# Attention scores on TensorE: two float32r parts and three products in quarters of the partitions, in place of three bf16 parts and six products in halves

## The chip, the cores and the metric

The kernel is one program on one core of a Trainium2 chip. The metric is the device time of one execution in microseconds (us). TensorE (PE) does the matrix products, VectorE (DVE), ScalarE (ACT) and GpSimd (POOL) the rest of the arithmetic, and SyncE (SP) issues most of the DMAs. Each engine runs its own instructions in their written order and waits for the others by semaphores.

## The reference, cut to what matters

The input x is 16 sequences of 512 tokens with 128 features. Each sequence is normalised and then goes through attention with 16 heads of 8 features, and through a layer of 16 experts of which each takes 32 tokens a sequence.

```python
xn = _layernorm(x, axis=-1)
qkv = (xn @ Wqkv + bqkv).reshape(B, L, 3, H, Hd)      # H = 16, Hd = 8
q, k = apply_rope(q, k)                               # q*cos + rotate_half(q)*sin
scores = jnp.einsum('bhqd,bhkd->bhqk', q, k) / math.sqrt(Hd)
probs = jax.nn.softmax(scores, axis=-1)
out = jnp.einsum('bhqk,bhkd->bhqd', probs, v)
attention = out.transpose(0, 2, 1, 3).reshape(B, L, D) @ Wout + bout
router_logits = jax.nn.silu(xn @ router_w1) @ router_w2
expert_weights, token_indices = jax.lax.top_k(softmax over tokens, 32)
expert_out = (silu(xg @ w1) * (xg @ w2)) @ w3         # for each expert
x = x + attention + combine(token_indices, expert_out * expert_weights)
```

The scores of a head contract over 8 features only, and they have to be as good as float32.

## The kernel before, in words

**Prologue.** `route_body` runs once for each of the 16 sequences: DVE computes statistics (L812 to L826), POOL the normalised rows (L987, L981), PE the transposes and the router's products, ACT copies. Within rows 5 to 7 POOL also splits q and k of sequence 0 (`split_qk`, L993). Then come the top 32 tokens of each expert (DVE) and twelve steps of maxima in advance (`LEAD = 12`).

**Parts.** `split_qk` takes q or k of a sequence, multiplied by the rotary table (`full`, L1003), and makes three bf16 parts of it: high (L1006), the rest (L1008), middle (L1010), low (L1012). `store_parts` (L326) writes six copies to DRAM in the order of `Q_PARTS` and `K_PARTS`, and `fill_stacks` (L339) reads them back so that one head's six copies of 8 features lie in 48 partitions. Two heads lie side by side, one from partition 0 and one from partition 64 (`HALF`). One product over 48 rows is so the sum of six products of parts. `SLOTS = 3` sequences are held.

**The main loop** has 16 sequences of 16 steps, and a step has four tiles (j = 0 to 3). In each, PE computes one score tile for the maximum (`score_for_max`, L536, queries on the partitions), of the step 12 ahead, and one for the exponential (`score_for_exp`, L549, keys on the partitions). DVE reduces the first to row maxima (L845), ACT takes the exponential of the second (L787). Each has three PSUM banks: tile n of the maxima waits for the reduce of n - 3, and the same holds for the exponentials. After j = 1 PE multiplies the probabilities of two steps earlier by v (`times_v`, L561: four column tiles of 32, float32), into one bank, and after each fourth such product ACT copies the bank out (`save_oT`, L741) before the next begins. After j = 3 stands one task of `TASK_AT`: the projections of q, k (L514) and v (L519), the experts' products (L628, L635, L641), the output projection (L569) or a transpose of maxima (L526). Steps 0, 8 and 15 have none. All tasks share the bank `misc`, so each waits until ACT or DVE has read the one before it. "value" waits for "gate" to go through ACT (`th`, L769) and DVE (`gated`, L943).

**The maxima** of eight steps (a chunk) are transposed (step 4 "c0", step 12 "c1"), ACT and DVE split them into two bf16 parts (L721, L850), and SP writes these as rows 48 and 49 of `q_stack`, against two rows of ones in `k_stack` (`move_cmax`, L402, four DMAs a chunk). So the product over 50 rows is the score minus its maximum. The first score for the exponential of step 0 or 8 waits for these DMAs (L544). The rows of ones come from DRAM by two DMAs at the start (`set_one_rows`, L356).

**Row groups.** Which half a tile lies in alternates with j: `head` gives the exponential's tile half j % 2, `score_tile` gives the maximum's tile the other one. Four score matmuls stand between two full-array operations of PE; in what follows they are called a group of scores.

SP's order within a sequence is: the last of the four copies of outputs, denominators, weights, `xT`, `move_cmax`, `store_oT`, `store_rden`, `spread_rden`, `store_parts` and `fill_stacks` of the sequence two ahead, `store_oT`, `move_cmax`, `store_oT`.

## Time and profile before

| what | value |
|---|---|
| time, median of 3 runs | 950.28 us (949.04 to 950.67) |
| the profiled execution's own time | 954.89 us |
| its span in the profile | 953.1 us |
| PE busy | 829.9 us (87%) |
| DVE busy | 753.3 us (79%) |
| ACT busy | 674.3 us (71%) |
| POOL busy | 460.8 us (48%) |
| mean granted TensorE clock | 0.939 |

The profile is of one execution. "Busy" joins an engine's instructions as the profiler records them. A busy PE is not a PE at its peak, since matmuls are pipelined and their ends are modelled: the distance from one start to the next says more. From about 165 us to 890 us the loop repeats every 48 us, at the full clock. A timeline row gives the start, the duration of the merged instructions, the engine, the line, what is written and read with its shape, the count, and in brackets the idle time before it with what ended it.

### The profile page before, as it was taken

The numbers are of one execution on the slowest core, as the hardware profiler recorded it, in microseconds if no ns is written. First come the engines' busy times: TensorE is split into PE (matmuls) and PEld (weight loads), VectorE is DVE, ScalarE is ACT, GpSimd is POOL, SyncE is SP. The second block draws the span as 40 slices with busy tenths as digits, with TensorE's granted clock in tenths as the row PEclk, the third lists the DMA queues.
The fourth block names the chain that finished last, engine by engine and source line by source line (L and its number), as shares of the span: only waits on it lengthen the run. The fifth ranks groups of instructions, "written<-read, shape, count | busy, mean of one in ns | idle before, by whom it ended". The sixth has DMA issues, their size and how long they took to land.

```text
span 953.1 us, 14918 instructions
## 1 busy us (share of the span) xinstructions
PE 829.9 (87%) x5034; PEld 239.5 (25%) x5034; DVE 753.3 (79%) x1394; ACT 674.3 (71%) x1322; POOL 460.8 (48%) x443
## 2 busy tenths in 40 slices
PE   5766494999999999999999999999999999999870
PEld 2221010222223232322222322232223232323220
DVE  5435498898989898989898989898989898999400
ACT  1323103888888888888888888888888888888860
POOL 7977212436463636363636373727273637233232
PEclk9878555999999999999999999999999999999995
DMA  5598460435656565555555556565646464631222
GB/s 160 156 313 221 117 160 13 109 55 139 93 141 92 142 90 143 91 137 96 136 98 130 102 123 109 126 106 124 109 111 124 92 130 97 124 71 21 42 28 40
DMA packets 99869, 107.47 MB, mean 113 GB/s; under 512 B 18565, under 2 KB 84614, under 8 KB 96646
## 3 DMA queue, kind: packets, MB, share of 16 engines
q1 hardware_dynamic: 79570, 93.41, 40.4%
q0 software_dynamic: 19712, 12.59, 11.4%
q8 instruction: 40, 0.66, 0.3%
q10 hardware_dynamic: 512, 0.53, 0.2%
q14 instruction: 35, 0.29, 0.1%
HBM read 58.24 MB, written 51.90 MB: 116 GB/s over the span
## 4 chain that ended last, share of the span: by engine, by line
PE 59%; DVE 21%; ACT 6%; POOL 5%; issue 4%; DMA 3%; SPq 0%; POOLq 0%; ACTq 0%; DVEq 0%
PE psum L561 19%; DVE mx L845 16%; PE psum L536 14%; PE psum L549 6%; PE psum L635 6%; PE psum L514 4%; PE psum L641 4%; ACT probsT L787 4%; POOL probsT L981 3%; DVE gated L943 2%; PE psum L569 2%; PE psum L519 2%; ACT th L769 2%; DMA logits_dram<-lg 1%; POOL rstd L987 1%
## 5 line engine op out<-in xcount | busy, mean ns | idle before, releaser
L845 DVE TENSOR_REDUCE mx<-psum 128x1 f32<-128x512 f32 x1024 | 644.0, 682 | 73.0 <-PE psum L536 72.7
L787 ACT ACTIVATE probsT<-psum 128x512 f32<-128x512 f32 x1024 | 565.5, 600 | 130.0 <-PE psum L549 126.2
L536 PE MATMUL psum<-k_stack,q_stack 48*128 48x512 bf16 x1024 | 337.5, 396 | 24.3 <-DVE mx L845 20.2
L549 PE MATMUL psum<-q_stack,k_stack 50*128 50x512 bf16 x1024 | 318.8, 386 | 1.3 <-ACT probsT L787 1.2
L561 PE MATMUL psum<-probsT,v_ones 128*32 128x512 f32 x2048 | 273.6, 606 | 4.8 <-ACT oT L741 3.0
L536 PEld LDWEIGHTS psum<-k_stack,q_stack 48*128 48x128 bf16 x1024 | 70.3, 94 | 384.5 <-DVE mx L845 367.7
L1030 POOL DMA_INDIRECT out_dram<-ys,idx_all x64 | 101.4, 1584 | 19.2 <-issue 14.6
L1044 POOL TENSOR_TENSOR att_sum<-att,bout_bv 128x512 f32<-128x512 f32 x16 | 20.3, 1268 | 151.4 <-ACT att L746 151.4
L635 PE MATMUL psum<-xe,w 128*128 128x512 f32 x128 | 72.0, 645 | 5.6 <-DVE gated L943 3.4
L1018 POOL DMA_INDIRECT xg<-xn_rows,idx_all x64 | 62.5, 976 | 19.8 <-issue 19.8
L1040 POOL TENSOR_TENSOR onorm<-num,rden_all 128x512 f32<-128x512 f32 x16 | 20.3, 1271 | 106.8 <-DMA rden_all<-rden_dram 106.8
L549 PEld LDWEIGHTS psum<-q_stack,k_stack 50*128 50x128 bf16 x1024 | 66.4, 94 | 18.2 <-ACT probsT L787 15.3
L1024 POOL TENSOR_TENSOR ys<-y_raw,w_all 128x512 f32<-128x512 f32 x16 | 16.5, 1034 | 109.7 <-ACT y_raw L774 109.7
L561 PEld LDWEIGHTS psum<-probsT,v_ones 128*32 128x32 f32 x2048 | 41.7, 108 | 90.4 <-issue 84.0
L981 POOL TENSOR_SCALAR probsT<-probsT,mean,rstd 128x128 f32<-128x128 f32 x64 | 50.0, 793 | 1.7
L1003 POOL TENSOR_TENSOR full<-raw,consts 128x512 f32<-128x512 f32 x32 | 40.2, 1278 | 19.4 <-ACT raw L668 19.1
L514 PE MATMUL psum<-xT,wqk 128*128 128x512 f32 x60 | 36.6, 694 | 9.0 <-DMA xT<-xT_dram 8.3
L943 DVE SCALAR_TENSOR_TENSOR gated<-th,psum 128x512 f32<-128x512 f32 x32 | 22.0, 688 | 25.7 <-ACT th L769 25.7
L741 ACT COPY oT<-psum 128x512 f32<-128x512 f32 x64 | 38.0, 593 | 1.2 <-PE psum L561 1.2
L641 PE MATMUL psum<-w_sb,hT 128*128 128x128 f32 x256 | 37.1, 288 | 0.0
L1008 POOL TENSOR_TENSOR rest<-full,split 128x512 f32<-128x512 f32 x32 | 36.2, 1147 | 0.0
L1012 POOL TENSOR_TENSOR split<-rest,split 128x512 bf16<-128x512 f32 x32 | 36.2, 1147 | 0.0
(91 smaller groups left out, 559.3 us busy)
## 6 DMA issues: line engine op xcount, KB each, us to landing
stack_dram<-split SPq DMA_DIRECT2D x32, 384.0 KB, 3.9
q_stack<-stack_dram SPq DMA_DIRECT2D x32, 384.0 KB, 6.1
k_stack<-stack_dram SPq DMA_DIRECT2D x32, 384.0 KB, 9.2
stack_dram<-split SPq DMA_DIRECT2D x32, 256.0 KB, 4.1
o_dram<-oT SPq DMA_DIRECT2D x256, 18.0 KB
probsT<-in_L_attn_x_dram SPq DMA_DIRECT2D x16, 256.0 KB, 3.3
xn_rows<-probsT SPq DMA_DIRECT2D x16, 256.0 KB, 3.4
xT_dram<-xT SPq DMA_DIRECT2D x16, 256.0 KB, 2.2
```

The lines of the kernel that those rows point to most:

```text
L514: nc.tensor.matmul(misc, wqk[:, n, :], xT_of(b), start=True, stop=True).then_inc(misc_done, 1)
L536: nc.tensor.matmul(psum[:, SM[n % 3], :], q_stack[rows, b % SLOTS, a, m * P:(m + 1) * P], k_stack[rows, b % SLOTS, a, :], start=True, stop ...
L549: nc.tensor.matmul(psum[:, ST[m % 3], :], k_stack[rows, b % SLOTS, a, i * P:(i + 1) * P], q_stack[rows, b % SLOTS, a, :], start=True, stop ...
L561: last = nc.tensor.matmul(psum[32 * j:32 * j + 32, PV, :], v_ones[:, b % 2, i, head(g, j)[2], :], probsT[:, 4 * (step % 3) + j, :], start= ...
L635: nc.tensor.matmul(misc, w12[:, par, n, f * P:(f + 1) * P], xe[:], start=True, stop=True).then_inc(misc_done, 1)
L641: last = nc.tensor.matmul(misc[:, t * P:(t + 1) * P], hT[:, f, t * P:(t + 1) * P], w3_sb[:, par, f, :], start=(f == 0), stop=(f == NF - 1))
L787: nc.scalar.activation(probsT[:, 4 * (step % 3) + j, :], psum[:, ST[m % 3], :], ACT.Exp, scale=SCALE).then_inc(exp_done, 1)
L845: nc.vector.tensor_reduce(mx[:, chunk % 2, at:at + 1], psum[:, SM[n % 3], :], AX_X, ALU.max).then_inc(max_done, 1)
L943: nc.vector.scalar_tensor_tensor(gated[:], th[:], 1.0, misc, ALU.add, ALU.mult).then_inc(misc_free, 1)
L981: last = nc.gpsimd.tensor_scalar(xn[:, u, t, :], xt[:, u, t, :], mean[:, par, t:t + 1], rstd[:, par, t:t + 1], ALU.subtract, ALU.mult)
L1018: nc.gpsimd.indirect_dma_start(xg[:, b % 2, t, :], None, xn_rows, bass.IndirectOffsetOnAxis(ap=idx_all[:, b * T + t:b * T + t + 1], axis=0 ...
L1030: nc.gpsimd.indirect_dma_start(out_rows, bass.IndirectOffsetOnAxis(ap=idx_all[:, b * T + t:b * T + t + 1], axis=0), ys[:, t, :], None, com ...
```

## The change

The score parts become float32r (a 4-byte type that keeps a shorter mantissa). Each of q and k has two parts, high and low. Three products (high by high, high by low, low by high) take 24 rows, and with the two rows of maxima 26. So four heads lie side by side in quarters of 32 partitions. `head` and `score_tile` give the four matmuls of a group four different quarters. `split_qk` has 3 operations a matrix in place of 5. The stores to DRAM are two DMAs a matrix (512 KB and 256 KB) in place of three, the loads of the stacks are 8 DMAs a sequence of half the size each in place of 4, and `move_cmax` has 8 DMAs a chunk in place of 4, each of 8 rows of 512 bytes in place of 16 rows of 256 bytes. The rows of ones are no longer loaded: DVE sets all of `k_stack` (128 partitions by 6144 elements) to 1.0 as its second instruction, and the loads then overwrite rows 0 to 23 of each quarter.

```diff
-Q_PARTS = (0, 1, 2, 0, 1, 0)
-K_PARTS = (0, 0, 0, 1, 1, 2)
-SCORE_ROWS = 8 * len(Q_PARTS)
+PRODUCTS = 3
+SCORE_ROWS = HD * PRODUCTS
 STACK_ROWS = SCORE_ROWS + 2
-HALF = 64
+QUARTER = 32
...
-SPLIT_STEPS = 10
+SPLIT_STEPS = 6
...
 def head(g, j):
-    r, a = j % 2, 2 * g + j // 2
-    return r, a, 8 * r + a
+    return j, g, 4 * j + g
 def score_tile(t, j):
-    b, g, i = t // 16, t % 16 // 4, t % 4
-    return b, 1 - j % 2, 2 * g + i // 2, 2 * (i % 2) + j // 2, t // 8
+    return t // 16, (j + 2) % 4, t % 16 // 4, t % 4, t // 8
...
-        q_stack = sb("q_stack", [P, SLOTS, HEADS // 2, S], BF16)
-        k_stack = sb("k_stack", [P, SLOTS, HEADS // 2, S], BF16)
+        q_stack = sb("q_stack", [P, SLOTS, HEADS // 4, S], F32R)
+        k_stack = sb("k_stack", [P, SLOTS, HEADS // 4, S], F32R)
-        rest = sb("rest", [P, 2, S])
-        split = sb("split", [P, 2, 3, S], BF16)
+        split = sb("split", [P, 2, 2, S])
-        cmax = sb("cmax", [32, 2, 2, P], BF16)
+        cmax = sb("cmax", [32, 2, 2, P])
...
             def store_parts(b):
-                    at = 0
-                    for part, c in enumerate((3, 2, 1)):
-                        src = split[:, n, 0:c] if n == 0 else split[:, n, part:part + 1].broadcast_to([P, c, S])
-                        sp.dma_start(stack_dram[b % 2, n, at:at + c].rearrange("c q s -> q c s"), src
+                    high, low = split[:, n, 0:1], split[:, n, 1:2]
+                    if n == 0:
+                        sp.dma_start(stack_dram[b % 2, n, 0:2].rearrange("c q s -> q c s"),
+                                     high.broadcast_to([P, 2, S])).then_inc(split_out, DMA)
+                        sp.dma_start(stack_dram[b % 2, n, 2], low[:, 0]).then_inc(split_out, DMA)
...
             def fill_stacks(b):
+                if b < SLOTS:
+                    sp.wait_ge(ones_set, 1)
-                    for r in range(2):
+                    for r in range(4):
                         sp.dma_start(
-                            stack[HALF * r:HALF * r + SCORE_ROWS, slot].rearrange("p a s -> p (a s)"),
-                            stack_dram[b % 2, n].rearrange("c (d r a) s -> r (c d) (a s)", r=2, a=8)[r]
+                            stack[QUARTER * r:QUARTER * r + SCORE_ROWS, slot].rearrange("p a s -> p (a s)").bitcast(F32),
+                            stack_dram[b % 2, n].rearrange("c (d r a) s -> r (c d) (a s)", r=4, a=4)[r]
...
-            set_one_rows()
...
             def move_cmax(chunk, no):
-                for r in range(2):
+                for r in range(4):
                     for part in range(2):
-                        row = HALF * r + SCORE_ROWS + part
+                        row = QUARTER * r + SCORE_ROWS + part
                         sp.dma_start(
-                            q_stack[row:row + 1, b % SLOTS, 4 * half:4 * half + 4, :].rearrange(
-                                "p a (m q) -> p (a m) q", m=KB),
-                            cmax[16 * r:16 * r + 16, chunk % 2, part, :]).then_inc(cmax_in[chunk % 2], DMA)
+                            q_stack[row:row + 1, b % SLOTS, 2 * half:2 * half + 2, :].rearrange(
+                                "p a (m q) -> p (a m) q", m=KB).bitcast(F32),
+                            cmax[8 * r:8 * r + 8, chunk % 2, part, :]).then_inc(cmax_in[chunk % 2], DMA)
...
-                rows = slice(HALF * r, HALF * r + SCORE_ROWS)
+                rows = slice(QUARTER * r, QUARTER * r + SCORE_ROWS)
...
-                rows = slice(HALF * r, HALF * r + STACK_ROWS)
+                rows = slice(QUARTER * r, QUARTER * r + STACK_ROWS)
...
         def _(dve):
-            nc.vector.memset(one[:], 1.0).then_inc(ones_set, 1)
+            nc.vector.memset(one[:], 1.0)
+            nc.vector.memset(k_stack[:].bitcast(F32), 1.0).then_inc(ones_set, 1)
...
                 for at in range(first, end):
                     k, n = divmod(at, 2)
-                    high, middle, low = (split[:, n, part, :] for part in range(3))
+                    high, low = (split[:, n, part, :] for part in range(2))
                     if k == 0:
                         pool.wait_ge(misc_free, qk_task(b, n) + 1)
+                        op = nc.gpsimd.tensor_tensor(full[:, n], raw[:, n], emb, ALU.mult)
+                    elif k == 1:
+                        pool.wait_ge(split_step, SPLIT_STEPS * b + at - 1)
+                        after(pool, split_out, 4 * DMA * b)
+                        op = nc.gpsimd.tensor_copy(high.bitcast(F32R), full[:, n])
                     else:
                         pool.wait_ge(split_step, SPLIT_STEPS * b + at - 1)
...
-                    elif k == 2:
-                        op = nc.gpsimd.tensor_tensor(rest[:, n], full[:, n], high, ALU.subtract)
-                    elif k == 3:
-                        op = nc.gpsimd.tensor_copy(middle, rest[:, n])
-                    else:
-                        op = nc.gpsimd.tensor_tensor(low, rest[:, n], middle, ALU.subtract)
+                        op = nc.gpsimd.tensor_tensor(low.bitcast(F32R), full[:, n], high, ALU.subtract)
                     op.then_inc(split_step, 1)
```

The column of `mx` that a maximum goes to, the semaphore counts of the changed DMAs (4 to 8, 6 to 4) and the float32r casts of `cmax` (L721, L850) follow from this.

## Rows read from the trace of the kernel before

**Rows 1.** The chain that ended last, share of the span by engine.

```profile
PE 59%; DVE 21%; ACT 6%; POOL 5%; issue 4%; DMA 3%; SPq 0%; POOLq 0%; ACTq 0%; DVEq 0%
```

**Rows 2.** Groups by line: count | busy us, mean ns of one | idle before.

```profile
L845 DVE TENSOR_REDUCE mx<-psum 128x1 f32<-128x512 f32 x1024 | 644.0, 682 | 73.0 <-PE psum L536 72.7
...
L536 PEld LDWEIGHTS psum<-k_stack,q_stack 48*128 48x128 bf16 x1024 | 70.3, 94 | 384.5 <-DVE mx L845 367.7
...
L641 PEld LDWEIGHTS psum<-w_sb,hT 128*128 128x128 f32 x256 | 31.0, 191 | 13.2 <-issue 13.2
```

**Rows 3.** Timeline of one half-step and its neighbours, PE, DVE (start us, us, instruction).

```profile
501.37 1.06 PE L561 MATMUL psum<-probsT,v_ones 128*32 128x512 f32 x8
...
502.36 0.39 PE L536 MATMUL psum<-k_stack,q_stack 48*128 48x512 bf16 x1
502.37 0.60 PE L549 MATMUL psum<-q_stack,k_stack 50*128 50x512 bf16 x2
502.59 0.38 PE L536 MATMUL psum<-k_stack,q_stack 48*128 48x512 bf16 x1
502.79 1.29 DVE L845 TENSOR_REDUCE mx<-psum 128x1 f32<-128x512 f32 x2 [0.28 <-PE psum L536]
...
502.90 1.12 PE L514 MATMUL psum<-xT,wqk 128*128 128x512 f32 x2
...
503.96 0.39 PE L536 MATMUL psum<-k_stack,q_stack 48*128 48x512 bf16 x1
```

**Rows 4.** Timeline, three `times_v`: one step, and the two 15 and 16 steps later.

```profile
402.20 1.07 PE L561 MATMUL psum<-probsT,v_ones 128*32 128x512 f32 x8
...
447.71 1.06 PE L561 MATMUL psum<-probsT,v_ones 128*32 128x512 f32 x8
...
450.20 0.64 PE L561 MATMUL psum<-probsT,v_ones 128*32 128x512 f32 x4
```

**Rows 5.** Timeline, last `times_v` of four heads, its copy, the next.

```profile
510.15 1.06 PE L561 MATMUL psum<-probsT,v_ones 128*32 128x512 f32 x8
...
512.58 0.59 ACT L741 COPY oT<-psum 128x512 f32<-128x512 f32 x1
...
513.32 1.06 PE L561 MATMUL psum<-probsT,v_ones 128*32 128x512 f32 x8
```

**Rows 6.** Timeline, an expert's gate product and the value product after it.

```profile
514.85 1.12 PE L635 MATMUL psum<-xe,w 128*128 128x512 f32 x2
...
518.23 1.12 PE L635 MATMUL psum<-xe,w 128*128 128x512 f32 x2 [0.17 <-DVE gated L943]
```

**Rows 7.** Timeline of the last sequence: two scores in different halves, then `times_v`.

```profile
900.89 0.10 PEld L549 LDWEIGHTS psum<-q_stack,k_stack 50*128 50x128 bf16 x2 [0.76 <-issue]
900.90 0.39 PE L549 MATMUL psum<-q_stack,k_stack 50*128 50x512 bf16 x2
...
901.22 1.06 PE L561 MATMUL psum<-probsT,v_ones 128*32 128x512 f32 x8
```

**Rows 8.** Tile `cmax`: issue ns (min/median/max) and landing.

```profile
L409 SPq DMA_DIRECT2D q_stack<-cmax x128: 514/589/1484, 135.2 to 895.0; - x128
...
DMA to landing us min/median/max: 1.7/2.0/4.0
```

**Rows 9.** Timeline: four issues of "c1", and the next sequence's first exponential score.

```profile
439.92 3.32 SPq L409 DMA_DIRECT2D q_stack<-cmax  x4
...
446.67 0.38 PE L549 MATMUL psum<-q_stack,k_stack 50*128 50x512 bf16 x1
```

**Rows 10.** Timeline: DVE's first work on x.

```profile
3.60 0.87 DVE L812 BATCH_NORM_STATS2 stats<-probsT 128x6 f32<-128x128 f32 x4 [2.75 <-DMA probsT<-in_L_attn_x_dram]
```

**Rows 11.** Groups by line: POOL's split operations and its fill of `v_ones`.

```profile
L1008 POOL TENSOR_TENSOR rest<-full,split 128x512 f32<-128x512 f32 x32 | 36.2, 1147 | 0.0
...
L1010 POOL CAST split<-rest 128x512 bf16<-128x512 f32 x32 | 18.5, 602 | 0.0
...
L1055 POOL MEMSET v_ones<- 128x1536 f32 x2 | 2.7, 1378 | 0.0
```

More of the change, by code:

```diff
@@ L9 @@
 BF16 = mybir.dt.bfloat16
+F32R = mybir.dt.float32r
 I32 = mybir.dt.int32
@@ L354, in first_rows @@
                 load_x(b + 4, u)
-            def set_one_rows():
-                for r in range(2):
-                    sp.dma_start(
-                        k_stack[HALF * r + SCORE_ROWS:HALF * r + STACK_ROWS].rearrange("p c a s -> p c (a s)"),
-                        fill[1:3, 0:HEADS // 2 * S].rearrange("p (c n) -> p c n", c=1
-                                                              ).broadcast_to([2, SLOTS, HEADS // 2 * S])
-                    ).then_inc(fill_in, DMA)
-            set_one_rows()
             phase1(first_rows, 0)
@@ L543, in score_for_exp @@
                     chunk = 2 * b + s // 8
-                    pe.wait_ge(cmax_in[chunk % 2], 4 * DMA * (chunk // 2 + 1))
+                    pe.wait_ge(cmax_in[chunk % 2], 8 * DMA * (chunk // 2 + 1))
                 after(pe, exp_done, m - 2)
@@ L646, in _ @@
             pe.wait_ge(v_ones_set, 1)
-            pe.wait_ge(fill_in, 2 * DMA)
             for b in range(B):
@@ L719, in high_part @@
                 act.wait_ge(misc_done, no + 1)
-                after(act, cmax_in[chunk % 2], 4 * DMA * (chunk // 2))
-                nc.scalar.mul(cmax[:, chunk % 2, 0, :], misc[0:32, 0:P], -1.0).then_inc(chi_made, 1)
+                after(act, cmax_in[chunk % 2], 8 * DMA * (chunk // 2))
+                nc.scalar.mul(cmax[:, chunk % 2, 0, :].bitcast(F32R), misc[0:32, 0:P], -1.0).then_inc(chi_made, 1)
             def router_exp(t):
@@ L849, in low_part @@
                 dve.wait_ge(chi_made, chunk + 1)
-                nc.vector.scalar_tensor_tensor(cmax[:, chunk % 2, 1, :], misc[0:32, 0:P], -1.0,
+                nc.vector.scalar_tensor_tensor(cmax[:, chunk % 2, 1, :].bitcast(F32R), misc[0:32, 0:P], -1.0,
                                                cmax[:, chunk % 2, 0, :], ALU.mult, ALU.subtract).then_inc(misc_free, 1)
@@ L988, in route_body @@
                 layer_norm(b, par, u)
-                for row, first, end in ((5, 0, 4), (6, 4, 7), (7, 7, SPLIT_STEPS)):
+                for row, first, end in ((5, 0, 3), (6, 3, SPLIT_STEPS)):
                     if is_row(b, row):
```

21 lines of the change are left out of this document (8 added, 13 removed).

## The prediction

> **What bounds the kernel now.** I read the chain of waits first. It gives PE 59% and DVE 21% of the span, ACT only 6% [rows 1]. Then the stretches: from 165 to 890 us the loop repeats, 48.0 us for 16 steps [rows 4]. So 244 of the 256 steps carry both kinds of score tile (the last 12 have no maxima left), 15.25 repeats. What a repeat costs has to be read from the starts in the timeline, not from the busy shares.
>
> A half-step of PE is one full-array operation and one group of four scores. `times_v` takes 0.99 us from its start to the next group (501.37 to 502.36) and a projection 1.06 (502.90 to 503.96). The group between them takes 0.54: its second pair starts 0.23 after the first, since two heads share each half of the array, and the next operation 0.31 later [rows 3]. A step with a full task is thus 2 x 0.54 + 0.99 + 1.06 = 3.13 us of PE, and four maxima need only 4 x 0.63 = 2.5 of DVE (644.0 us over 1024 reduces) [rows 2]. DVE idles 0.28 us before such a pair [rows 3]. The 16 steps fall into four kinds:
> - Five steps (tasks k, v, gate0, o, y1) are bound by PE alone.
> - Four steps (1, 5, 9, 13) hold the change of the `times_v` bank: last `times_v` of four heads, scores, two exponentials, copy by ACT, next `times_v`. That loop takes 513.32 - 510.15 = 3.17 us [rows 5], as long as PE's own path.
> - Three steps (7, 8, 10) follow a gate. From gate to value, through ACT and DVE, are 518.23 - 514.85 = 3.38 us [rows 6], also longer than 3.13.
> - Four steps (4, 12, 15, 16) have no task or a small one and take 2.49 us [rows 4]: DVE's pace.
>
> **The group after the change.** Four scores lie in four quarters, so they can stream side by side. The trace has two scores side by side in two halves: the next operation starts 0.32 us after them [rows 7]. If four quarters behave as two halves, the group falls from 0.54 to 0.32.
>
> What the trace lacks is float32r. Two costs are open. The stream: one bf16 pass moves 512 columns in 0.23 us [rows 3], and a float32 matmul is two instructions of about (1.06 - 0.2) / 2 = 0.43 us each. [...]
> The weight load: 48x128 bf16 takes 94 ns, 128x128 float32 takes 191 [rows 2]. A float32r load lies between them, and may even be serial over the quarters. The load stands ahead of the group's first matmul, because in the row shown the loads start with the group, at 900.89, and not under the operation before it [rows 7]. I take 191, the nearest row by bytes: +0.10 us before the group's stream. The four loads I take as parallel: two bf16 loads for the two halves take 0.10 together, hardly more than one [rows 7]. The group is then 0.32 + 0.10 = 0.42, a saving of 0.12 a group, but every score's result also comes 0.10 later after its release.
>
> [...] No row here shows a float32r load. [...]
>
> **Sum over a repeat, with slow loads.** Five PE-bound steps gain 2 x 0.12 each: -1.2. The four bank loops get 0.10 later scores against a path of PE that gets shorter: +0.05 each, +0.2. The two gate-to-value chains contain one score's latency each: +0.2. The four steps at DVE's pace: with three banks, the maximum after `times_v` is issued one reduce plus three tiles ahead. Its path is group 0.32 + `times_v` 0.99 + 0.43 from issue to reduce (502.36 to 502.79) + some 0.05 of signalling = 1.79, against three reduces, 1.88. With slow loads it is 0.42 + 0.99 + 0.53 + 0.05 = 1.99. That is over, by 0.1 to 0.2 a step: +0.7. Sum -0.1 us a repeat, x 15.25 = -1.5 us. So almost all of the gain on PE is given back in latency.
>
> **Maxima on their way.** Each chunk has 8 DMAs in place of 4, at 0.59 us of SP each by the median [rows 8], up to 3.32 / 4 = 0.83 in the row shown. For "c1" SP starts at 439.92 and the first score that needs them starts at 446.67 [rows 9], 6.75 later. The last of eight is issued after 7 x 0.59 = 4.1 (or 5.8) and lands 2.0 later, at 6.1 (or 7.8). So the cover of 6.75 is nearly used up. Behind the blocked score in PE's queue are the maxima, and DVE waits for them. The price is between 0 and about 1 us a sequence: 0 to 16 us. I take 2 in all. "c0" has 3 steps of some 3.2 us before its use and stays covered. Behind `move_cmax` in SP's queue stand `store_oT`, `store_rden` and the stacks, 2.4 us later. The stacks are for two sequences ahead; their stores are two DMAs fewer and their loads four more a sequence, with the same bytes. I count these at nothing: the slack of the stacks is a whole sequence. If it were gone, each sequence would start up to 2 us late.
>
> **Prologue.** Removed from POOL, whose rows run back to back there: one rest (1147 ns) and one cast (602) a matrix, 2 x 1.75 = 3.5 us of sequence 0 [rows 11], and 0 to 2 us of gaps between them. I take float32r writes as equal to the ones shown. Added: DVE's fill of `k_stack`, 6144 elements a partition. POOL's fill has 1378 ns for 1536, which gives 5.5 us; DVE's reduce has 0.6 us for 512, which gives 7.2. I take 6.3. It ends at about 7.1 us, and the first work on x now starts at 3.60 [rows 10]: +3.5 us (2.8 to 4.5 from the two ends), and the chain of the prologue starts there. Net 0, between -2.7 and +1. The two loads of ones leave SP, where nothing waited.
> [...]
>
> For splits of later sequences POOL has idle time (48% busy), so nothing comes of them.
>
> **Sum.** In the profiled execution's own time: 954.9 - 1.5 + 2 + 0 = 955.4. That execution is 4.6 us above the median of the runs, so in the runs' terms 950.3 + 0.5, which I state as 951 us.
>
> **The rivals.**
> - Fast loads (A). The group is 0.32 and latencies stay. Four PE-bound steps gain 0.44, the fifth ("o", held by DVE's backlog after the gates) 0.2: -1.95 a repeat, the bank loops, gates and DVE-paced steps nothing. -30 us, plus 2 to 4 for the maxima, whose cover shrinks: 950.3 - 27 = 923. For it: bf16's own 94 ns. Against it: the only 4-byte load shown with 128 columns is 191.
> - Loads one after another (B). The fourth quarter waits for three more loads of about 0.10: group 0.32 + 0.10 + 0.3 = 0.72, +0.18. The eleven full steps go from 3.16 to some 3.46, the others +0.2: +4.3 a repeat, +66, about 1016. This is the mechanism on the slower side; it decides from a group longer than 0.54. For it: a weight load of all 128 columns. Against: the two loads of rows 7 overlap, though loads that short would show little of an order.
> - A stream of 0.43 (C), with fast or slow loads: group 0.54 or 0.64 and results 0.2 or 0.3 later. Every kind of step gets some 0.2 to 0.35 longer: +47 to +84, 997 to 1035. If four quarters don't stream side by side at all, the group is about 1.0: beyond 1050.
> - The maxima's DMAs end last at each "c1" (D): +1 us a sequence, 966.
> - That the change doesn't do what it says: the four matmuls wait for banks rather than rows. In the five PE-bound steps DVE idles before each pair, so the banks are free; I give that nothing of its own.
>
> **How the numbers follow.** Forecast (slow parallel loads, 943 to 960): 0.42. A 0.25, B 0.18, C and worse 0.09, D 0.06. A measurement tells 0.2%, 1.9 us, from no change. The forecast's own spread lies around zero: 0.15 of its 0.42 is faster by more, 0.14 within, 0.13 slower by more. Faster 0.25 + 0.15 = 0.40, same 0.14, slower 0.46. The range takes in A and B: 919 to 1018.
>
> **What would show it.** The float32r weight load's mean (94 or 191), and whether four of them overlap; a group's length from `times_v`'s end to the next operation (0.42; 0.32 for A; over 0.54 for B or C); starts of `times_v` 2.9 apart in the PE-bound steps and 2.65 in the DVE-paced ones; the fill of `k_stack` at about 6.3 us and the first statistics after it; a wait for `cmax` before the first exponential score of a sequence. A group of 0.42 with steps of 2.49 unchanged would refute the latency term and bring some -12 us. A group under 0.35 would refute the forecast.

## The result, and the profile after

The changed kernel takes 979.05 us (median of 4 runs, 977.03 to 980.31) where the kernel before, measured beside it, took 950.11 (949.04 to 950.67). The ratio is 1.030, with an interval from 1.028 to 1.033. The forecast was 951: the time is 28 us above it, beyond the forecast's own stretch (943 to 960) and inside the range that also took in the rivals (919 to 1018). The profiled execution took 980.26 us with a span of 978.5, against 954.89 and 953.1 before. So 25.4 us of span have to be found in the two traces. The medians are 28.9 apart: the execution of before that was profiled took 4.6 us more than its median, the one of the changed kernel 1.2 more, and no trace shows where before's 4.6 lie.

The page of the changed kernel, first its busy times and the row of the granted clock, then the chain:

```profile
PE 831.8 (85%) x5034; PEld 305.2 (31%) x5034; DVE 758.9 (78%) x1395; ACT 670.1 (68%) x1322; POOL 411.2 (42%) x379
...
PEclk9988655999999999899999899998999999999995
...
PE 54%; DVE 17%; ACT 11%; POOL 7%; issue 6%; DMA 3%; SPq 1%; ACTq 0%; POOLq 0%; DVEq 0%
```

The chain has moved from PE and DVE to ACT [rows 1]: 11% for 6%. That fits longer latencies on the way to the exponentials. The clock row has something new. Before, it stood at 9 from the first slice of the loop to the last but one. Here three slices in the loop stand at 8.

Groups by line (count | busy us, mean ns of one | idle before), answering to [rows 2] and [rows 11]:

```profile
L836 DVE TENSOR_REDUCE mx<-psum 128x1 f32<-128x512 f32 x1024 | 645.6, 681 | 94.2 <-PE psum L527 87.6
L527 PEld LDWEIGHTS psum<-k_stack,q_stack 24*128 24x128 f32 x1024 | 129.8, 189 | 374.8 <-DVE mx L836 359.4 <-issue 4.7
L540 PEld LDWEIGHTS psum<-q_stack,k_stack 26*128 26x128 f32 x1024 | 122.5, 184 | 18.0 <-ACT probsT L777 15.2 <-DMA q_stack<-cmax 1.1 <-issue 0.9
...
L998 POOL TENSOR_TENSOR split<-full,split 128x512 fp32r<-128x512 f32 x32 | 39.9, 1265 | 0.0
```

A float32r load of 24 rows takes 184 to 189 ns, twice the 94 of the bf16 load of 48 rows. DVE's idle time before a maximum grew from 73.0 to 94.2 us in all.

The timeline (start us, us, instruction) of a half-step like that of [rows 3], between `times_v` and a full task (there of step 2, here of step 14), PE and its weight loads:

```profile
500.82 1.06 PE L552 MATMUL psum<-probsT,v_ones 128*32 128x512 f32 x8 [0.24 <-ACT oT L731]
501.82 0.18 PEld L527 LDWEIGHTS psum<-k_stack,q_stack 24*128 24x128 f32 x1 [0.84 <-DVE mx L836]
...
501.83 0.18 PEld L540 LDWEIGHTS psum<-q_stack,k_stack 26*128 26x128 f32 x1
501.83 0.49 PE L540 MATMUL psum<-q_stack,k_stack 26*128 26x512 f32 x1
502.25 1.16 PE L632 MATMUL psum<-w_sb,hT 128*128 128x128 f32 x8
...
509.19 1.07 PE L552 MATMUL psum<-probsT,v_ones 128*32 128x512 f32 x8
512.46 1.06 PE L552 MATMUL psum<-probsT,v_ones 128*32 128x512 f32 x8 [0.27 <-ACT oT L731]
```

Four loads start within 0.01 us, each 0.18 long, and the next operation starts at 502.25: the group takes 0.43 us where it took 0.54. The last two rows are the bank loop of [rows 5]: 3.27 us for 3.17.

The starts of the first `times_v` of each step give the 16 steps of one repeat. The columns carry the numbers of `TASK_AT`, with step 0 of the next sequence as 16; in both traces step 1 is told by the projection of q that follows its `times_v`. From 450.20 before and from 460.67 after, in us:

```
step          1    2    3    4    5    6    7    8    9   10   11   12   13   14   15   16   sum
before     3.16 3.13 3.17 2.49 3.16 3.13 3.38 2.91 3.17 3.34 3.16 2.49 3.17 3.16 2.49 2.49  48.0
after      3.27 2.92 2.96 2.70 3.27 2.92 3.62 3.00 3.27 3.27 2.98 2.70 3.27 2.95 2.70 2.70  48.5
```

By the prediction's four kinds: the bank loops (1, 5, 9, 13) cost 0.42 more, the steps at DVE's pace (4, 12, 15, 16) 0.84 more, 0.21 each, the steps after a gate (7, 8, 10) 0.26 more, and the five PE-bound ones (2, 3, 6, 11, 14) 1.02 less. So a repeat costs 0.5 us more and not 0.1 less.

Seven of the fifteen repeats are longer than that, 50.3 to 51.4 us in six of them and 48.95 in one. The granted clock says why. Busy time by stretch (us, busy us and count by engine, granted clock as a share of the full clock, DMA share, GB/s):

```profile
404.00:418.00 14.00, 12.64 (x56) 3.42 (x55) 8.52 (x14) 8.37 (x16) 11.44 (x10) 0.63 0.31 44
418.00:556.00 138.00, 130.07 (x882) 48.55 (x882) 123.30 (x203) 113.31 (x225) 55.00 (x47) 1.00 0.50 117
556.00:566.00 10.00, 9.59 (x44) 2.52 (x40) 6.12 (x11) 6.03 (x12) 7.96 (x7) 0.66 0.36 47
...
608.00:616.00 8.00, 7.58 (x34) 1.74 (x32) 4.83 (x8) 4.84 (x10) 6.58 (x5) 0.57 0.44 53
...
656.00:667.00 11.00, 10.40 (x50) 2.78 (x46) 7.56 (x13) 7.12 (x15) 9.07 (x7) 0.69 0.34 42
```

The third number from the end is the clock; it is 1.00 in the stretches between, and from 667 to 924. Four times in the loop it falls to 0.50 (the recorded texts call that 1.2 GHz, and 1.00 2.4 GHz) for some 6 to 10 us: 30.6 us at 0.50 between 172 and 924, worked out from stretches of 4 us as twice the missing share. The same stretch of before has none:

```profile
172.00:923.00 751.00, 716.88 (x4751) 206.03 (x4750) 650.53 (x1070) 629.10 (x1238) 352.15 (x316) 1.00 0.53 105
```

The timeline at the second fall:

```profile
554.99 1.06 PE L552 MATMUL psum<-probsT,v_ones 128*32 128x512 f32 x8
...
556.35 0.50 PE L527 MATMUL psum<-k_stack,q_stack 24*128 24x512 f32 x1
...
557.27 0.65 PE L527 MATMUL psum<-k_stack,q_stack 24*128 24x512 f32 x1 [0.41 <-DVE mx L836]
...
557.86 1.94 PE L552 MATMUL psum<-probsT,v_ones 128*32 128x512 f32 x8
559.72 0.79 PE L527 MATMUL psum<-k_stack,q_stack 24*128 24x512 f32 x1
...
560.45 2.08 PE L505 MATMUL psum<-xT,wqk 128*128 128x512 f32 x2
```

`times_v` of 1.06 us takes 1.94, and the score's own row goes from 0.50 to 0.79. The projection of q (L505) marks the `times_v` at 557.86 as that of step 1. All four falls begin at this place, between the `times_v` of step 16 and that of step 1: at 407.6, 557.3, 608.5 and 659.8. Steps 15 and 16 are the only two in a row without a task on PE; together they take 5.40 us where they took 4.98. From 552 to 556 PE was busy for 3.83 of 4 us, so it wasn't a long idle time that preceded the fall.

With the 15 repeats added up, 25.4 us of span divide like this: the loop starts 1.1 us later (165.58 for 164.49); the steady repeat costs 15 x 0.5 = 7.5; the excess over 48.5 at low clock is some 15.6, less 0.9 that before has in its first repeat, so about 15 (of these about 2 in the first repeat, where the clock rises later than before, the rest at the four falls); and what stands behind the repeats costs about 2. The clock is the largest part, and the forecast had no term for it.

### The profile page after: what moved, and what is told of

Read it like the earlier page. It is cut to its first block, busy times and chain, and to the rows that moved or that the text cites. A ratio compares the mean times of both kernels' runs of the same rounds, so it can differ in the third digit from the quotient of the medians.

```text
span 978.5 us, 15015 instructions
## 1 busy us (share of the span) xinstructions
PE 831.8 (85%) x5034; PEld 305.2 (31%) x5034; DVE 758.9 (78%) x1395; ACT 670.1 (68%) x1322; POOL 411.2 (42%) x379
## 4 chain that ended last, share of the span: by engine, by line
PE 54%; DVE 17%; ACT 11%; POOL 7%; issue 6%; DMA 3%; SPq 1%; ACTq 0%; POOLq 0%; DVEq 0%
PE psum L552 22%; PE psum L527 18%; DVE mx L836 12%; ACT probsT L777 6%; POOL probsT L972 5%; PE psum L626 4%; PE psum L505 3%; ACT oT L731 3%; DVE gated L934 2%; PE psum L540 2%; PE psum L632 2%; PE psum L560 2%; PE psum L510 2%; ACT th L759 2%; POOL rstd L978 2%
## 5 line engine op out<-in xcount | busy, mean ns | idle before, releaser
L836 DVE TENSOR_REDUCE mx<-psum 128x1 f32<-128x512 f32 x1024 | 645.6, 681 | 94.2 <-PE psum L527 87.6
L527 PE MATMUL psum<-k_stack,q_stack 24*128 24x512 f32 x1024 | 326.2, 519 | 23.5 <-DVE mx L836 20.7
L540 PE MATMUL psum<-q_stack,k_stack 26*128 26x512 f32 x1024 | 312.6, 504 | 2.0 <-ACT probsT L777 1.2
L552 PE MATMUL psum<-probsT,v_ones 128*32 128x512 f32 x2048 | 279.8, 618 | 16.1 <-ACT oT L731 16.0
L527 PEld LDWEIGHTS psum<-k_stack,q_stack 24*128 24x128 f32 x1024 | 129.8, 189 | 374.8 <-DVE mx L836 359.4
L540 PEld LDWEIGHTS psum<-q_stack,k_stack 26*128 26x128 f32 x1024 | 122.5, 184 | 18.0 <-ACT probsT L777 15.2
L505 PE MATMUL psum<-xT,wqk 128*128 128x512 f32 x60 | 42.0, 788 | 10.6 <-DMA xT<-xT_dram 9.8
L998 POOL TENSOR_TENSOR split<-full,split 128x512 fp32r<-128x512 f32 x32 | 39.9, 1265 | 0.0
L484 PE MATMUL psum<-consts,probsT 128*128 128x128 f32 x64 | 12.1, 320 | 27.8 <-POOL probsT L972 27.8
```

Of the source, the lines that this page charges most:

```text
L505: nc.tensor.matmul(misc, wqk[:, n, :], xT_of(b), start=True, stop=True).then_inc(misc_done, 1)
L527: nc.tensor.matmul(psum[:, SM[n % 3], :], q_stack[rows, b % SLOTS, a, m * P:(m + 1) * P], k_stack[rows, b % SLOTS, a, :], start=True, stop ...
L540: nc.tensor.matmul(psum[:, ST[m % 3], :], k_stack[rows, b % SLOTS, a, i * P:(i + 1) * P], q_stack[rows, b % SLOTS, a, :], start=True, stop ...
L552: last = nc.tensor.matmul(psum[32 * j:32 * j + 32, PV, :], v_ones[:, b % 2, i, head(g, j)[2], :], probsT[:, 4 * (step % 3) + j, :], start= ...
L836: nc.vector.tensor_reduce(mx[:, chunk % 2, at:at + 1], psum[:, SM[n % 3], :], AX_X, ALU.max).then_inc(max_done, 1)
```

## The experiments

**Theory 1:** the float32r loads and the latency behind them cost the 0.5 us a repeat, and the clock falls since the shorter score groups leave steps in which less streams through the array (steps 15 and 16 above all). **Rival:** what was lost lies in float32r itself, or in the longer chain of DMAs and POOL, and the clock falls whatever the scores do.

### A filler in the thin steps (e1_filler), and more of it (e9_more_filler)

```diff
+            def filler(no):
+                start_task(no)
+                nc.tensor.matmul(misc[:, P:3 * P], ident, emb[:, 0:2 * P], start=True, stop=True)
             def task(b, s):
+                if s == 15 or (s == 0 and b > 0):
+                    filler(TASK_NO[b if s == 15 else b - 1, "y1"] + 1)
+                elif name in ("c0", "c1") and (b, name) in TASK_NO:
+                    filler(TASK_NO[b, name])
```

One float32 matmul whose output nobody reads, in each of the steps 4, 12, 15 and 16.

> The changed kernel (979 us) with one small matmul more (float32, 128 rows by 256 columns, into an unused part of the bank misc, some 0.55 us of PE) in steps 4, 12, 15 and 16 of each sequence, where PE has 0.6 us to spare. In the changed kernel's trace the granted clock falls to 1.2 GHz four times in the loop, 30.6 us in all, each time after a run of such steps, and the repeats that hold it are 1.8 to 2.9 us longer than the steady 48.50. Theory 1 (the quarter groups leave the array idle for longer, and the clock falls by that): with the filler the clock stays at 2.4 GHz in the loop, all repeats are 48.5, and the time is 979 - 14 = 965. Rival 2 (a wait of another kind holds PE up, and the low clock follows it): the long repeats stay, 979. Rival 3 (the clock falls by float32r itself, whatever the array's idle time): the same number of falls, 979 or a little more.

Measured: 973.33 us (970.07 to 979.58), a ratio of 1.025 with an interval from 1.020 to 1.030. The time of 965 was not reached. The groups by line give 43.9 us for the 124 fillers. The stretches show their effect, first around the time of the second fall, then in the last sequence:

```profile
556.00:560.00 4.00, 3.72 (x26) 1.12 (x30) 3.10 (x6) 3.46 (x8) 3.29 (x3) 1.00 0.51 67
...
900.00:904.00 4.00, 3.71 (x18) 0.98 (x14) 2.20 (x4) 2.01 (x5) 0.00 (x0) 0.50 0.26 74
```

The first repeat takes 50.06 us and the others 48.5 (the last 48.3), with the clock at 1.00. So 43.9 us more work on PE cost nothing in a repeat, and in this execution no repeat holds a fall. A fall of 17.1 us at 0.50 came in their place in the last sequence, from 896 to 915, where the steps without projections have no filler; at half the clock it is worth some 8.5 us, so only 5.7 of the forecast 14 came back. The four executions differ: 970.07 and 971.18 us at a mean clock of 0.940 and 0.941, 979.58 at 0.928, which is that of the changed kernel. So these fillers don't hold the clock every time. The run supports the part of theory 1 on the clock, and shows that the 0.5 us a repeat is no matter of the clock: the steady repeat stays at 48.5.

The second kernel adds fillers in step 8 and in steps 1 to 3 of the last sequence, and moves the fill of `k_stack` as e4_late_ones below does.

```diff
+                if b == B - 1 and s in (1, 2, 3):
+                    filler(TASK_NO[b - 1, "y1"] + 1)
+                elif s == 8:
+                    filler(TASK_NO[b, "value0"] + 1)
```

> The changed kernel with the late fill of e4, the filler matmuls of e1, and fillers in step 8 and in steps 1 to 3 of the last sequence too. In e1's profiled execution the loop held the full clock in all repeats (48.53 us) but fell once in the last sequence, for 17 us. If the clock is all that is left beside the loads: no fall after the start of the loop, all repeats 48.5, and 950.3 + 15.25 x 0.5 + 1 + 1.4 (later first steps) - 3.9 = 956 to 962, with a narrow spread. If the falls have another cause than PE's activity, the spread of e1 (970 to 980) stays, and 967 or more.

Measured: 967.46 us (964.30 to 970.39) against 951.89 beside it, a ratio of 1.016 (1.013 to 1.019). The 956 to 962 named for a clock that holds was missed. The fall in the last sequence is gone, but one comes between 693 and 700 (6.8 us at 0.50, a repeat of 52.15), in spite of the fillers. So filling works mostly, and not always: the mean clock of all four executions is 0.939 to 0.943, where the changed kernel's four have 0.927 to 0.929. The spans in the two traces, this one's and before's, are 14.3 us apart: 7.5 for the repeats, 3.6 for that fall, 0.8 for one more long repeat (49.29), 3.0 behind the repeats, and the loop starts 0.7 earlier.

### The same places in bf16 (e2_bf16_quarters)

Stacks, parts and maxima are bf16 here, with two parts as in the changed kernel, so the scores are less exact than those of either kernel, and every DMA of the stacks carries half the bytes. Quarters, products and queues are the same.

```diff
-        q_stack = sb("q_stack", [P, SLOTS, HEADS // 4, S], F32R)
-        k_stack = sb("k_stack", [P, SLOTS, HEADS // 4, S], F32R)
+        q_stack = sb("q_stack", [P, SLOTS, HEADS // 4, S], BF16)
+        k_stack = sb("k_stack", [P, SLOTS, HEADS // 4, S], BF16)
...
-        cmax = sb("cmax", [32, 2, 2, P])
+        cmax = sb("cmax", [32, 2, 2, P], BF16)
```

> The changed kernel with bf16 in place of float32r in the parts, the stacks and the maxima: same quarters, rows, products and instructions, two bf16 parts only, so the scores are less exact, and half the bytes in the DMAs of parts and maxima. Theory 1 (the weight load's 0.09 us more is what eats the gain): loads of 93 ns, a group of 0.33 us in place of 0.43, PE-bound steps of 2.74, steps at DVE's pace of 2.49 again, a repeat of 46.2 where the clock holds. Four or more falls of the clock at 3 us each remain, since the array is idle for still longer: 925 to 945. Rival 3 (the clock falls by float32r itself): no falls, 46.2 throughout, 922 to 926. Rival 4 (the quarters themselves are slow, by waits for banks or rows): a repeat stays over 48, 970 or more.

Measured: 925.44 us (923.66 to 926.21), a ratio of 0.974 (0.972 to 0.975). Groups by line and a timeline of two DVE-paced steps:

```profile
L527 PEld LDWEIGHTS psum<-k_stack,q_stack 24*128 24x128 bf16 x1024 | 64.2, 91 | 387.0 <-DVE mx L836 369.9 <-issue 3.1
...
L790 DVE MEMSET k_stack<- 128x6144 bf16 x1 | 5.2, 5178 | 1.3 <-issue 1.3
```

```profile
480.32 1.07 PE L552 MATMUL psum<-probsT,v_ones 128*32 128x512 f32 x8
481.32 0.38 PE L527 MATMUL psum<-k_stack,q_stack 24*128 24x512 bf16 x1
...
481.79 0.38 PE L527 MATMUL psum<-k_stack,q_stack 24*128 24x512 bf16 x1
...
482.80 1.06 PE L552 MATMUL psum<-probsT,v_ones 128*32 128x512 f32 x8
```

These are steps 15 and 16. The steps take 2.48 us, not 2.70; a repeat takes 46.27, not 48.5, and no stretch of the loop is below 1.00 (0.0 us at 0.50 up to 895). This is rival A's time (923) with rival A's cause: 91 ns a load, the bank loops at 3.16 as before, four PE-bound steps 0.40 to 0.43 shorter (A: 0.44) and "o" 0.17 (A: 0.2). Of the 54.7 us of span to the changed kernel, 15 x 2.2 = 33 are the loads and the latency behind them, some 14 the clock, 4.9 the start of the loop (160.66 for 165.58), and 2 what stands behind the repeats. But theory 1 had four falls or more here, since the groups are shorter still, and a rival had this very outcome, no fall and 922 to 926: the clock falls by float32r itself. So the shorter group alone isn't the cause; whether the type is, e6 and the bursts below decide. The kernel carries the same arrangement in quarters and gains by it. What made the changed kernel slower is therefore not the quarters but what the type does to them. That the DMAs of the stacks and the maxima carry half the bytes here has little part in it: in the changed kernel the scores wait for them once, for 1.1 us (below).

### Two scores in one quarter (e3_same_quarter, e6_bf16_same_quarter)

The maximum's score of a head takes the quarter of its exponential's, so a pair of heads fills two quarters and not four.

```diff
-    return t // 16, (j + 2) % 4, t % 16 // 4, t % 4, t // 8
+    return t // 16, j, t % 16 // 4, t % 4, t // 8
```

> The changed kernel with the two tiles of each j in the same quarter (score_tile gives quarter j in place of j + 2): float32r as before, but the four matmuls of a group have only two quarters. Theory 1: the second of each pair waits for the first to stream, so a group is 0.43 + 0.22 = 0.65 us, PE-bound steps take 3.35, a repeat 51 to 52, the array is never idle for long and the clock holds at 2.4 GHz in the loop: 992 to 1010. If the second load isn't hidden under the first stream, 0.75 a group and 1020 to 1030. Rival 4 (quarters don't stream side by side anyway): no change, 979. For rival 3 (float32r itself lowers the clock) the falls stay.

Measured: 1590.11 us (2 runs, 1589.79 and 1590.43), a ratio of 1.674 (1.670 to 1.677). No theory had this. The stretches and one group from the timeline:

```profile
170.00:200.00 30.00, 30.00 (x102) 10.36 (x99) 15.15 (x24) 14.43 (x28) 7.87 (x8) 0.50 0.20 68
...
1500.00:1520.00 20.00, 17.78 (x67) 5.41 (x64) 11.35 (x19) 10.34 (x20) 5.74 (x4) 0.50 0.22 32
```

```profile
800.73 0.80 PE L527 MATMUL psum<-k_stack,q_stack 24*128 24x512 f32 x2
801.32 0.63 PE L540 MATMUL psum<-q_stack,k_stack 26*128 26x512 f32 x2
801.88 1.08 PE L552 MATMUL psum<-probsT,v_ones 128*32 128x512 f32 x4
```

The clock is 0.50 in every stretch read from 170 to 1520, with PE busy for 30.00 of 30.00 us in the first: the engine enters the loop at 0.50 and is still there at 1520. A group takes 1.15 us and `times_v` 1.94. This turned the question: not how busy PE is, but how its work lies in the array.

The same edit on the bf16 kernel tells whether the type is needed for that:

> The same edit as e3 (both tiles of each j in the same quarter), but made on the bf16 kernel of e2. e3 took 1590 us with the clock at 1.2 GHz from the prologue to the end, though PE was 92% busy; e2 took 925 us without one fall in its loop. Theory A (float32r streams count less, as the chip sees activity, than bf16 streams): here the clock rises at the start of the loop and holds, a group is 0.33 + 0.22 = 0.55, a repeat 48, 945 to 955. Theory B (it is the use of one quarter twice, or the short rows, that keeps the clock low): 1.2 GHz here too, over 1400.

Measured: 1005.71 us (2 runs, 1001.87 and 1009.55) against 951.89, a ratio of 1.057 (1.052 to 1.062). It lies between the two expectations, and both miss. Three stretches, in the same columns:

```profile
465.00:484.00 19.00, 18.69 (x82) 4.06 (x84) 10.82 (x18) 10.58 (x21) 14.32 (x13) 0.64 0.45 82
484.00:877.00 393.00, 377.55 (x2402) 108.24 (x2394) 340.69 (x559) 314.67 (x620) 158.75 (x135) 1.00 0.37 76
877.00:903.00 26.00, 25.31 (x97) 5.89 (x97) 14.09 (x25) 13.47 (x27) 5.82 (x6) 0.50 0.26 50
```

The clock does rise in this one and falls several times in the loop (60.3 us at 0.50 from 165 on, in all). So falls need no float32r. A group takes 0.54 us as in [rows 3], and yet before doesn't fall in its trace: there each score has 48 rows and not 24. PE is busy for 18.69 of 19 us in the stretch at 0.64. With the clock at full, a repeat takes 50.13, 3.9 more than with four quarters: that is what streaming four side by side is worth against two tiles that share a quarter. Against the arrangement before (two tiles first in different halves, 48.0) it is 1.7.

Its falls also tell where the clock is at risk. Beside the start of the loop (9 us at 0.50) there are those at 313, 465 and 877 and a short one at 945. The first two begin where the four of the changed kernel do, behind steps 15 and 16; the one at 877 lies in the first sequence without the projections of q and k. The steady steps 15 and 16, at full clock, in four kernels:

| kernel | rows of a score | steps 15 and 16, us | PE busy in them, us | falls right behind them |
|---|---|---|---|---|
| before | 48, 50 | 4.98 | 4.33 | none |
| bf16 in quarters (e2) | 24, 26 | 4.97 | 4.37 | none |
| changed | 24, 26 | 5.40 | 4.82 | 4 |
| bf16, two in a quarter (e6) | 24, 26 | 5.41 | 4.91 | 2 |

The matmuls are the same in number and columns in all four. The two kernels that fall have PE busy for the larger share; what they have in common is scores of few rows and more time for the same work. This is what the traces show; no run changes only that time.

### A burst of one kind of score matmul (e7, e8, e12, e10, e11)

To measure the array's share by itself, 240 or 60 score matmuls stand ahead of the loop, in a stretch where the granted clock is 0.50. They write to banks whose content nobody reads.

```diff
+            start_task(TASK_NO[None, "route"])
+            for _ in range(60):
+                nc.tensor.matmul(misc, q_stack[0:SCORE_ROWS, 0, 0, 0:P], k_stack[0:SCORE_ROWS, 0, 0, :], start=True, stop=True)
```

In e7 this is the changed kernel (24 rows, float32r), in e8 the bf16 kernel (24 rows), in e12 the kernel before (48 rows, bf16).

> The changed kernel with 60 repeats of one float32r score matmul (24 rows, 512 columns, into the bank misc), back to back, ahead of the main loop, where the clock is at 1.2 GHz and PE waits for the routing. Nothing else runs on PE there. Theory A (float32r counts less): the clock stays at 1.2 GHz through the burst, 60 x 0.43 = 26 us. Theory B (streams count by their time, of whatever type): it rises within the burst, as under bf16.

> The same burst in the bf16 kernel of e2. Theory A: the clock rises to 2.4 GHz within the burst, after some 5 us, and the starts go from 0.43 to 0.22 us apart. Theory B: the same as in the float32r burst, whatever that does. If neither rises, 24 rows are too few for both, and what tells them apart is not the type alone.

> The burst of e8 in the kernel before: 60 bf16 score matmuls of 48 rows (six products) in one half of the partitions. Theory R: 48 rows at a time are half of what e11 has and twice what e8 has; if it rises here, the step between falling and rising lies between 24 and 48 rows of a stream without gaps, and the kernel before has the more active array in its groups. If it doesn't rise, one head at a time is too little in either layout.

For four quarters at once the loop has four matmuls, one a quarter, each to a bank of its own:

```diff
+            for _ in range(60):
+                for r, bank in ((0, 3), (1, 4), (2, 5), (3, 7)):
+                    rows = slice(QUARTER * r, QUARTER * r + SCORE_ROWS)
+                    nc.tensor.matmul(psum[:, bank, :], q_stack[rows, 0, 0, 0:P], k_stack[rows, 0, 0, :], start=True, stop=True)
```

> The burst of e7 in four quarters: 60 times four float32r score matmuls, one in each quarter, each quarter into its own free bank, ahead of the main loop, with the clock at 1.2 GHz and nothing else on PE. The bursts in one quarter did not raise the clock in 26 us, in float32r or in bf16. Theory R (how many rows of the array stream at a time is what differs): with four quarters at once it rises within the burst, for both types; then the changed kernel's falls come from its lower work in an interval, not from float32r. Theory A (float32r itself counts less): it rises in bf16 only. If it rises in neither, rows and type don't explain what the loop shows. If the loads of four quarters overlap, one round of four takes at most 0.43 + 0.21 us at 1.2 GHz, else 0.86 or more.

> The burst of e10 in the bf16 kernel of e2. Theory R and theory A both say that the clock rises within the burst; it should take as long to rise as e10 under R. A round of four takes 0.43 us at 1.2 GHz and 0.22 at 2.4 GHz if four quarters stream fully side by side.

Single runs, where only the burst is read: 987.05, 940.07, 964.97, 982.65 and 929.26 us. From the groups by line, e7:

```profile
L597 PE MATMUL psum<-k_stack,q_stack 24*128 24x512 f32 x60 | 26.0, 626 | 0.0
```

e10, and then its stretches:

```profile
L599 PE MATMUL psum<-k_stack,q_stack 24*128 24x512 f32 x240 | 16.2, 426 | 0.0
```

```profile
144.00:148.00 4.00, 4.00 (x37) 3.01 (x40) 3.90 (x10) 0.81 (x2) 0.00 (x0) 0.50 0.41 133
148.00:152.00 4.00, 4.00 (x72) 3.44 (x68) 3.83 (x9) 0.00 (x0) 0.00 (x0) 0.90 0.00 0
...
156.00:160.00 4.00, 4.00 (x78) 3.75 (x73) 0.41 (x2) 0.00 (x0) 0.00 (x0) 1.00 0.00 0
```

One stretch inside the burst of e7 and of e12 each, for comparison:

```profile
160.00:164.00 4.00, 4.00 (x11) 3.07 (x10) 0.00 (x0) 0.00 (x0) 0.00 (x0) 0.50 0.00 0
```

```profile
156.00:160.00 4.00, 4.00 (x10) 1.33 (x9) 0.00 (x0) 0.00 (x0) 0.00 (x0) 0.50 0.00 0
```

All five have PE busy for 4.00 of 4 us. With 60 matmuls in one quarter (e7 26.0 us, e8 25.8) or in one half with 48 rows (e12, 25.8) the clock stays at 0.50 through the whole burst. With four quarters at once it goes to 1.00 in both types, in e10 after some 4.5 us and in e11, which reads 0.57 from 143 to 147 and 1.00 from 147, after some 6.7. So neither float32r nor PE's busy time decides it here: what streams in the array beside the one matmul does. (The four also write to four banks in place of one; no run tells that from the four quarters.) In e10 the clock falls again from about 165 to 173; between the burst and the loop PE was busy for 2.25 us of the 4 from 160 on.

The bursts settle a second question. At full clock the starts of two rounds of four lie 0.227 us apart in e10's trace (float32r) and 0.216 in e11's (bf16). The counts in the stretches also hold matmuls that reach over their edges, so the time of a round isn't 4 us over the count. At 0.50 one matmul takes 0.43 in both types (26.0 / 60 in e7, 25.8 / 60 in e8). The 0.43 is twice the 0.216 of a round at 1.00. So float32r streams like bf16, in one instruction a product (60 for the 60 of e7, where `times_v` in float32 has 2048 for 1024), and in an unbroken burst all but 0.01 us of its loads lies under the matmuls before them. In the kernel the load stands in the path: each group starts with it when what it waited for is there (501.82 above).

### The fill moved out of the prologue (e4_late_ones), and the best kernel (e13_bf16_late_ones)

```diff
-            nc.vector.memset(k_stack[:].bitcast(F32), 1.0).then_inc(ones_set, 1)
...
+                if is_row(b, 12):
+                    nc.vector.memset(k_stack[:].bitcast(F32), 1.0).then_inc(ones_set, 1)
                 statistics(b, par, u)
```

> The changed kernel with DVE's fill of k_stack moved from its start to the point ahead of the statistics of sequence 12, where DVE waits 14 us for x. Theory 1: the fill's 5.18 us stand at the head of the prologue's chain, the first POOL row starts 3.5 us earlier again, and the main loop starts 3.5 us earlier: 975.5. Rival: the prologue is held by x arriving late behind the copy of x to the output (10.8 us of waiting in the chain at 66 us), so an earlier start is given back there: 979.

Measured: 975.13 us (972.21 to 985.08), a ratio of 1.028 (1.021 to 1.035), 3.9 below the changed kernel and near the 975.5 expected. The interval is wide and takes in the changed kernel's ratio, so the times alone don't show the gain; the traces do, where the first `times_v` of the loop starts at 161.83 for 165.58, 3.75 us earlier. The spread goes with the clock: the four executions have a mean of 0.913 (985.08) to 0.930. The two profiled executions, of this kernel and of the changed one, fall at the same four places of the loop. The timeline of DVE, first in the changed kernel and then here:

```profile
2.12 5.18 DVE L790 MEMSET k_stack<- 128x6144 f32 x1 [1.26 <-issue]
7.21 0.81 DVE L803 BATCH_NORM_STATS2 stats<-probsT 128x6 f32<-128x128 f32 x4
```

```profile
3.64 0.87 DVE L802 BATCH_NORM_STATS2 stats<-probsT 128x6 f32<-128x128 f32 x4 [2.79 <-DMA probsT<-in_L_attn_x_dram]
...
57.29 5.18 DVE L851 MEMSET k_stack<- 128x6144 f32 x1 [1.23 <-issue]
```

The first statistics start at 3.64 for 7.21; at 57.29 the same 5.18 us cost nothing that can be seen at the start of the loop.

The same move on the bf16 kernel:

> The bf16 kernel of e2 (925.4 us) with the late fill of e4 (which gave 3.9 us). The two touch different stretches, so 925.4 - 3.9 = 921.5, a ratio of 0.970 to the kernel before. If the prologue is held by the arrival of x instead, 925.

Measured: 921.92 us (5 runs, 920.26 to 924.34) against 952.69, a ratio of 0.968 (0.966 to 0.970). With scores less exact than either kernel's, it is the fastest of all. Its loop isn't free of falls, though. The stretches around 804:

```profile
165.00:804.00 639.00, 582.16 (x4215) 182.29 (x4207) 597.45 (x982) 548.94 (x1090) 282.01 (x240) 1.00 0.40 84
804.00:814.00 10.00, 9.14 (x53) 3.00 (x53) 6.12 (x11) 5.87 (x12) 5.46 (x5) 0.66 0.59 116
```

One fall, and a last repeat of 48.98 us where the fourteen before took 47.31 and 46.27. It comes in the first sequence without the projections of q and k, so that steps 15, 16, 1 and 2 in a row lack a full task, and it begins in the last of them. The quarters in bf16 aren't free of the risk either: one fall here and none in e2's profiled execution. The loop starts at 155.51 for e2's 160.66. The quarters and the three products are worth 3.2% if the parts are bf16.

## Why the prediction missed

The forecast had +0.5 us in the runs' terms and the measurement is +28.9. The mechanism of the loads was right, and two terms were off, both upward. That the range holds 979.05 is luck: its upper part was put there for loads one after another (B), which didn't happen, while the cause of the largest part, the clock, was not in the forecast at all. Step by step:

- **Weight load.** 191 ns forecast, 184 to 189 measured, and four of them in parallel (all from 501.82 on). The nearest row by bytes was the right neighbour; in bf16 the same shape takes 91 ns (e2).
- **Stream.** The forecast's group has float32r stream as long as bf16, 0.22 us. No row of before shows that for float32r, so it was the author's estimate; the bursts show at most 0.23 for a round of four side by side at 1.00 (0.227 in e10). C fell, and so did B: no load waits for another.
- **Group.** 0.42 forecast, 0.43 measured.
- **What a repeat gains and loses.** The terms had the right sign and each came out somewhat worse: PE-bound steps -1.2 forecast, -1.02 measured; bank loops +0.2 forecast, +0.42 measured; gates +0.2 forecast, +0.26 measured; DVE-paced steps +0.7 forecast, +0.84 measured. Sum -0.1 against +0.5, worth 9 us over 15 repeats. The step that failed most is the bank loop: it was charged half of the load's 0.10 us, because PE's own path gets shorter, and it took 0.11, all of it. With fast loads (e2) the same loops take 3.16 as before. The DVE-paced steps were reckoned 0.1 to 0.2 us later each and are 0.21 later.
- **The clock.** This is the step that was missing altogether, and the largest: about 15 us. The forecast took 1.00 from the trace of before as given, and counted a shorter group on PE as a gain without asking what it does to the clock. e1's trace shows it for the loop: with matmuls that compute nothing added, the falls in its repeats are gone and they take 48.5. e2 and e13 show that quarters with fast loads bring none or one in place of four.
- **Maxima on their way.** 2 us forecast, 0 to 16 as bounds. The tile `cmax` in the changed kernel (issue ns min/median/max; then who waited: us, times) answers to [rows 8]:

```profile
L400 SPq DMA_DIRECT2D q_stack<-cmax x256: 625/629/964, 136.2 to 922.2; - x128
...
  PEld psum L540: 1.1, 1
  PE psum L540: 0.8, 1
```

  A wait comes once, at 404.92, and takes 1.1 us of PE's load queue, so D fell too. It stands 2.7 us ahead of the first of the four falls; the other three have none. The issues are slower than reckoned (629 ns each for 589) and still fit under the cover of [rows 9].
- **Prologue.** The fill took 5.18 us for 6.3, and the loop starts 3.75 earlier without it (e4) for 3.5 forecast. The loop starts 1.1 us later than before. Of the two rates between which 6.3 was taken, that of POOL's fill (5.5 us) was the nearer. The type made no difference (5178 ns in float32, and in bf16 in e2): 5178 ns over 6144 elements is 0.84 ns each. POOL's subtraction of the high part takes 1265 ns for 1147 before [rows 11], where that part was bf16; products of two 4-byte operands took 1278 before too (L1003). It lies in idle time of POOL.

The marks for the loads, for the group and for the steps were met: 2.92 to 2.98 us where 2.9 was named for the PE-bound ones, 2.70 where 2.65 was for the DVE-paced ones. The fill was shorter than its mark. A forecast can meet its marks and still miss the time when a term has none: nothing on this list would have told of the clock.

## What to carry to other kernels

Before a score or any small matmul is made shorter on PE, ask what its share of the array does for the clock: the arrangement before held a clock of 1.00 through the whole loop (172 to 923), the one with shorter groups lost it four times, at one and the same place. Take a wider type's weight load (184 to 189 ns here, 91 in bf16) as the latency of everything that waits for it, and charge it in full where a step ends on such a wait: the bank loops took 0.11 us of 0.10, not half. Before two rows of step times are compared, find the same instruction in both. Four small matmuls in four quarters of the rows are worth having, 46.27 us a repeat for 48.0 in two halves, but in the type whose load takes 91 ns.

## What the runs showed of the hardware

- A busy PE alone didn't bring the clock to 1.00. A burst of 26 us in one quarter (e7, e8) or one half of the rows (e12), busy for 4.00 of every 4 us, stays at 0.50; in four quarters at once the clock rises to 1.00 after 4.5 us (e10) and 6.7 (e11). In e3 it stood at 0.50 from 170 to 1520, with PE busy for 92% of the span, and the kernel took 1.67 times as long as the one before. No long idle time of PE stands ahead of the changed kernel's second fall (557.3): from 552 to 556 PE was busy for 3.83 of 4 us.
- Float32r loads of 0.18 us into four quarters start within 0.01 us of each other (changed kernel, 501.82), and lie under the stream before them where nothing had to be waited for: rounds of four in 0.227 us (e10), in bf16 0.216 (e11), both at 1.00.
- DVE's fill of 6144 elements a partition takes 5.18 us, with four bytes an element (changed kernel) or two (e2).

What stays open: what of the array's work the chip looks at; why the clock of e3 stays at 0.50 to 1520 where that of e6, with the same arrangement in bf16, rises; and why e9 falls once at 693 with fillers in place. That the falls in the changed kernel come from steps 15 and 16 rests on where all four begin, on two of e6 that begin there too, and on e1, whose trace has none in the repeats; whether the shorter groups or the longer steps bring them about is argued, not shown.
